# K/V weight units of one kind for two head groups, and V fills of 512 moving columns

## The chip, the cores and the metric

The kernel runs on all 8 cores of one Trainium2 chip. Each core works on 4 of the 32 sequences and nothing is exchanged between cores, so every core runs the same program on its own activations and the same weights. The metric is the device time of the slowest core, in microseconds (us); lower is better. The engines are PE (TensorE; PEld is its weight load), DVE (VectorE), ACT (ScalarE), POOL (GpSimd) and SP (SyncE, which issues most DMAs).

## The reference, cut to what matters

The reference is two models one after the other on `x` (32 x 64 x 256). The first is one layer with narrow heads (16 heads of 16): self attention, cross attention to `ctx`, MLP. The second has two cross-attention layers with wide heads (16 heads of 128) to the same `ctx`, and one MLP:

```python
qh = (q_in @ wq + bq).reshape(b, q_len, H, K)      # H = 16, K = 128
kh = (kv_in @ wk + bk).reshape(b, t, H, K)         # kv_in is ctx in both layers
vh = (kv_in @ wv + bv).reshape(b, t, H, K)
kh = jnp.concatenate([kh, broadcast(bias_k)], axis=1)
vh = jnp.concatenate([vh, broadcast(bias_v)], axis=1)
weights = softmax(einsum('bqhk,bthk->bhqt', qh, kh) / sqrt(K))
ctx = einsum('bhqt,bthk->bqhk', weights, vh).reshape(b, q_len, H * K)
return ctx @ wo + bo
```

K and V of the wide layers depend on `ctx` alone and not on `x`. So they can be computed at any time before they are used.

## The kernel before

A core has T = 256 tokens in NT = 2 halves of 128. Features of 256 are KD = 2 parts of 128. Weights come in 44 units of 128 x 1024 fp32 (512 KB). For each unit SP loads a `stage` buffer (5 of them), ACT copies it, rounded, to `ring_hi` (L516), and POOL (L471) or, for the five units in `LO_BY_DVE`, DVE (L654) writes the rest, `ring_lo = stage - ring_hi`. The ring has 9 slots. These two steps are a unit's "split". Every product is made of three fp32r matmuls (`three_halves`, L254: hi with hi, lo with hi, hi with lo), accumulated in a PSUM bank.

The 16 wide heads of a layer are 8 head groups of two, and g = 0 to 15 runs over the groups of both layers. A unit `("kv", g)` holds K and V weights of group g, 256 columns each. A **fill** is the work of PE into one of three PSUM banks `fill`, taken in turn:

- `K g`: keys of the two heads, transposed: weights stationary, the 256 tokens of `c` moving, 2 x 2 parts x 3 = 12 matmuls of 256 columns. ACT moves it out with the bias to `kT`, two activations (L574).
- `V g`: values by token: `c` stationary, weights moving, 2 token halves x 2 parts x 3 = 12 matmuls of 256 columns. DVE moves it out with the bias to `v` in one addition of 128 x 512 (L753).

A fill waits until the fill three before it in that bank has been moved out (`fill_free`).

What sets the order is one list, `STEPS`, written out by tables. All five engines go through the same list, and each does its part of every step in that order. `FILLS_BEFORE` says at which places K and V fills stand, and `SPLITS_BEFORE` where the splits stand. An engine never passes a step of its own that waits. The list of fills is one after the other: `K0 V0 K1 V1 V2 K2 K3 V3 ...` (`V_FIRST` names the groups that have V first).

The stages in the order of time: narrow self attention (to about 49.5 us), norm 1, narrow cross attention (55 to 82 us), norm 2, first MLP (88 to 100 us), norm 3, wide layer 0 (105 to 152 us), norm 4, wide layer 1 (156 to 202 us), norm 5, second MLP. Names in these: `E0` is the peak of scores (DVE, L726), with a shift by DVE in some, and the exponential (ACT, L551 or L557); `S0` and `T0` are the score matmuls (L900) and the transposes of probabilities (L910); `ctx0` turns the attention output into `ctxT_hi` (ACT, L564) and `ctxT_lo` (DVE, L744); `out0` projects it into `acc`, with the `hi` products first. A norm n is: DVE takes moments with the residual addition (L796, L623, L627, L631, in step `add`), POOL raises to the power (L481), DVE writes `z` (L661), PE turns it (L868) into two fill banks, and ACT (L529) and DVE (L672, L677) write `hT`. Fill steps stand between these.

Of the kernel before, what the change touches and what calls it, by code (L numbers as in the profile page):

```python
# [118 lines left out]
def placed(steps, items, before):  # L119
# [3 lines left out]
    for st in steps:  # L123
# [26 lines left out]
}  # L150
V_FIRST = {2, 7, 10, 15}

SPLITS_BEFORE = {
# [105 lines left out]
def build(nc, dram, out):  # L259
    with ExitStack() as ctx:  # L260
# [23 lines left out]
        kT_early = sb("kT_early", [P, KV_EARLY, 2, B, KEYS])  # L284
        v = [sb(f"v_{n}", [P, NT, 2 * HD1]) for n in range(KV_EARLY)]
        bk_rel = sb("bk_rel", [P, LAYERS * NH])
# [19 lines left out]
        kT = [kT_early[:, n, :, :, :] for n in range(KV_EARLY)] + [kT_late[:, n, :, :, :] for n in range(KV_SLOTS - KV_EARLY)]  # L306
        v += [sb(f"v_{n}", [P, NT, 2 * HD1]) for n in range(KV_EARLY, KV_SLOTS)]
        blocks = [sb(f"blocks_{n}", [P, 2, NT, P]) for n in range(2)]
# [110 lines left out]
        def _(sp):  # L419
# [6 lines left out]
            def load_bias_rows(chunk):  # L426
# [3 lines left out]
                if chunk >= 2:  # L430

                    sp.wait_ge(dve_took.sem, dve_took.after(("V", (chunk - 1) * BV_CHUNK - 1)))
                n = BV_CHUNK * 2 * HD1
# [19 lines left out]
            for n in range(6, len(UNITS)):  # L453
                load_unit(n)
                if chunk < LAYERS * PAIRS // BV_CHUNK and UNITS[n] == ("kv", chunk * BV_CHUNK - 1):
                    load_bias_rows(chunk)
                    chunk += 1
# [153 lines left out]
        def _(dve):  # L611
# [24 lines left out]
            def step(st):  # L636
# [172 lines left out]
        def _(pe):  # L809
# [40 lines left out]
            def step(st):  # L850
# [91 lines left out]
                elif kind in ("K", "Q"):  # L942
                    g = key[0]
                    u = ("kv", g) if kind == "K" else ("qo", g)
                    lo_wait(pe, u)
# [5 lines left out]
                    for odd in range(2):  # L951
                        last = columns(filled(st)[:, odd * T:(odd + 1) * T], c if kind == "K" else hT, u, odd * HD1, norm)
                    last.then_inc(full.sem, 1)
                elif kind == "V":
                    if key[0] in V_FIRST:
                        pe.wait_ge(c_lo.sem, c_lo.after("c"))
                        lo_wait(pe, ("kv", key[0]))
                    tokens(st, c, ("kv", key[0]), D).then_inc(full.sem, 1)
                elif kind == "S":
# [24 lines left out]
                elif kind == "PV":  # L984
                    g = key[0]
                    pe.wait_ge(T_taken.sem, T_taken.after(("T", g)))
                    pe.wait_ge(dve_took.sem, dve_took.after(("V", g)))
                    if g > 0:
                        pe.wait_ge(ctx_lo.sem, ctx_lo.after(("PV", g - 1, 1)))
                    for odd in range(2):  # L990
                        for t in range(NT):
                            first = odd * T + t * P
                            last = pe.matmul(C[:, first:first + P], v[g % KV_SLOTS][:, t, odd * HD1:(odd + 1) * HD1], blocks[g % 2][:, odd, t, :],  # L993
                                             start=True, stop=True)
# [127 lines left out]
```

## Time and profile before

| | us |
|---|---|
| median of 3 runs | 225.39 (222.96, 225.46, 225.39) |
| span of the profiled execution, slowest core (core 4) | 222.7 |
| spans of the other cores | 219.0 to 221.1 |
| PE busy | 201.2 (90%) |
| DVE busy | 142.3 (64%) |
| ACT busy | 136.7 (61%) |
| POOL busy | 105.6 (47%) |
| chain that ended last, share on PE | 61% |

Cores 3 and 4 have a stretch of half clock at about 39 to 42 us that the others do not have. The spans count from a core's first to its last instruction; the time of a run has what lies around it on top. PE is busy for 90% of the span, but the chain of work that ended last goes through PE for only 61% of it: in the norms and in the narrow attention it goes through DVE, ACT, POOL and DMA.

### The profile page before, as it was taken

To read this page: it belongs to the slowest core of one execution; us is meant where nothing else is said; L and a number is where in the kernel's file an instruction comes from. 1 tells how busy PE (TensorE), PEld (TensorE's weight loads), DVE (VectorE), ACT (ScalarE), POOL (GpSimd) and SP (SyncE) were. 2 spreads that over 40 slices of the span, in tenths; PEclk is the share of its full clock that TensorE was granted. 3 is DMA by queue.
4 is the path that set the end of the run, shared out by engine and by line. 5 is a ranking of instruction groups with operands and counts; after the bars stand their busy time and mean duration, and the time that the engine had idled before them with its cause. 6 is when DMAs were issued, how large, how long until landed. Compare 5 with 4: busy or idle time off the path is not lost.

```text
span 222.7 us, 4383 instructions; the slowest of 8 cores (219.0 to 222.7 us)
## 1 busy us (share of the span) xinstructions
PE 201.2 (90%) x1709; PEld 189.2 (85%) x1709; DVE 142.3 (64%) x331; ACT 136.7 (61%) x274; POOL 105.6 (47%) x62
## 2 busy tenths in 40 slices
PE   1786986998998998999999999999999999988994
PEld 1674975997987997998898999997999999887993
DVE  3182976458889677899465565618577656547681
ACT  2338239735476836975669867788536988751830
POOL 4355745951404183499504456438950268126400
PEclk9966799699999999999999999999999999999999
DMA  5993899400493235386810623225371232000001
GB/s 114 182 305 131 149 349 274 176 3 0 88 377 103 80 109 191 118 227 195 271 43 1 191 96 113 78 97 188 116 245 38 79 113 79 0 3 0 1 3 47
DMA packets 8437, 27.70 MB, mean 124 GB/s; under 512 B 928, under 2 KB 2144, under 8 KB 8416
## 3 DMA queue, kind: packets, MB, share of 16 engines
q1 hardware_dynamic: 8368, 27.39, 40.8%
q8 instruction: 14, 0.23, 0.4%
q14 instruction: 7, 0.06, 0.1%
q10 hardware_dynamic: 48, 0.02, 0.0%
HBM read 27.13 MB, written 0.28 MB: 123 GB/s over the span
## 4 chain that ended last, share of the span: by engine, by line
PE 61%; DMA 12%; ACT 9%; DVE 7%; POOL 5%; issue 2%; SPq 2%; DVEq 0%; ACTq 0%
PE fill L254 28%; PE acc L254 14%; PE C L993 7%; DMA heads<-in_cT 5%; DMA stage<-in_w_units 5%; POOL ring_lo L471 4%; PE S L972 4%; ACT ring_hi L516 3%; PE C L922 2%; PE fill L930 2%; ACT scores L557 2%; PE PT L982 1%; PE PT L910 1%; DVE z L661 1%; DMA bv_scratch<-bv_raw 1%
## 5 line engine op out<-in xcount | busy, mean ns | idle before, releaser
L471 POOL TENSOR_TENSOR ring_lo<-stage,ring_hi 128x1024 fp32r<-128x1024 f32 x39 | 94.4, 2435 | 91.4 <-ACT ring_hi L516 91.3
L516 ACT ACTIVATE ring_hi<-stage 128x1024 fp32r<-128x1024 f32 x44 | 45.8, 1062 | 11.2 <-DMA stage<-in_w_units 11.1
L254 PE MATMUL fill<-hT_hi,ring_hi 128*128 128x256 f32 x108 | 32.6, 306 | 3.2 <-POOL ring_lo L471 2.5
L254 PE MATMUL fill<-hT_hi,ring_lo 128*128 128x256 f32 x108 | 30.5, 287 | 0.0
L254 PE MATMUL fill<-hT_lo,ring_hi 128*128 128x256 f32 x108 | 29.1, 292 | 0.0
L777 DVE SCALAR_TENSOR_TENSOR ctxT_lo<-C,small_sb,ctxT_hi 128x256 fp32r<-128x256 f32 x32 | 14.0, 479 | 18.9 <-ACT ctxT_hi L595 18.9
L254 PEld LDWEIGHTS fill<-hT_hi,ring_hi 128*128 128x128 f32 x108 | 21.1, 196 | 5.0 <-POOL ring_lo L471 2.7
L574 ACT ACTIVATE kT_early<-fill,bk_rel 128x256 f32<-128x256 f32 x28 | 11.7, 471 | 18.2 <-PE fill L254 18.2
L254 PEld LDWEIGHTS fill<-hT_hi,ring_lo 128*128 128x128 f32 x108 | 21.2, 196 | 0.0
L254 PE MATMUL fill<-ring_hi,c_hi 128*128 128x256 f32 x68 | 20.8, 306 | 0.0
L254 PEld LDWEIGHTS fill<-hT_lo,ring_hi 128*128 128x128 f32 x108 | 20.2, 195 | 0.3
L254 PE MATMUL fill<-c_hi,ring_hi 128*128 128x256 f32 x68 | 20.1, 295 | 0.3 <-DVE v L753 0.3
L254 PE MATMUL acc<-ring_hi,ctxT_hi 128*128 128x256 f32 x72 | 19.8, 298 | 0.0
L254 PE MATMUL fill<-ring_lo,c_hi 128*128 128x256 f32 x68 | 19.5, 287 | 0.0
L254 PE MATMUL fill<-ring_hi,c_lo 128*128 128x256 f32 x68 | 19.4, 285 | 0.0
L254 PE MATMUL fill<-c_lo,ring_hi 128*128 128x256 f32 x68 | 19.2, 283 | 0.0
L254 PE MATMUL fill<-c_hi,ring_lo 128*128 128x256 f32 x68 | 19.2, 282 | 0.0
L254 PE MATMUL acc<-ring_lo,ctxT_hi 128*128 128x256 f32 x72 | 18.6, 280 | 0.0
L993 PE MATMUL C<-blocks,v 128*128 128x128 f32 x128 | 17.2, 277 | 1.2 <-ACT blocks L589 1.1
L993 PEld LDWEIGHTS C<-blocks,v 128*128 128x128 f32 x128 | 15.6, 191 | 1.8 <-ACT blocks L589 1.8
L576 ACT ACTIVATE q<-fill,small_sb 128x256 f32<-128x256 f32 x32 | 13.4, 470 | 5.1 <-PE fill L254 5.1
L589 ACT ACTIVATE blocks<-PT 64x256 f32<-64x256 f32 x32 | 12.0, 375 | 5.7 <-PE PT L982 5.5
(109 smaller groups left out, 493.4 us busy)
## 6 DMA issues: line engine op xcount, KB each, us to landing
stage<-in_w_units SPq DMA_DIRECT2D x44, 512.0 KB, 4.3
bv_rel<-bv_scratch SPq DMA_DIRECT2D x4, 512.0 KB, 6.1
rows_sb<-in_rows SPq DMA_DIRECT2D x1, 896.0 KB, 12.8
x_sb<-in_x SPq DMA_DIRECT2D x1, 256.0 KB, 2.7
heads<-in_cT SPq DMA_DIRECT2D x1, 256.0 KB, 11.9
out<-x_sb SPq DMA_DIRECT2D x2, 128.0 KB, 1.8
small_sb<-in_small SPq DMA_DIRECT2D x1, 188.0 KB, 3.7
masks<-in_masks SPq DMA_DIRECT2D x1, 160.0 KB, 10.7
```

What stands on the lines that cost most here:

```text
L254: done = pe.matmul(out, weights(a, part), moving(b, part), start=(first and n == 0), stop=(last and n == len(products) - 1))
L471: pool.tensor_tensor(lo[:, :], raw(key[0])[:, :], hi[:, :].bitcast(F32), ALU.subtract).then_inc(unit_lo[False].sem, 1)
L516: act.activation(unit(u)[0][:, :], raw(u)[:, :], ACT.Copy).then_inc(unit_hi.sem, 1)
L557: last = act.activation(to[:, b, i, :], s[:, b, i, :], ACT.Exp, bias=peak0[:, j, n:n + 1])
L574: last = act.activation(dst[:, odd, :, 0:SEQ], by_seq(src), ACT.Identity, bias=bk_rel[:, 2 * g + odd:2 * g + odd + 1])
L576: last = act.activation(dst[:, odd, :], src, ACT.Identity, bias=col("bq1", 2 * g + odd))
L589: last = act.activation(blocks[g % 2][part, :, :, part].rearrange("p e t q -> p t e q"), pt[part, :, :, :], ACT.Copy)
L777: dve.scalar_tensor_tensor(ctxT[g % CTX_SLOTS][1][:, odd, :], C[:, odd * T:(odd + 1) * T], col("xv1", 2 * g + odd), ctxT[g % CTX_SLOTS][0] ...
L922: last = pe.matmul(C[:, 0:2 * B * VW].rearrange("p (b i n) -> p b i n", b=2, n=VW)[:, :, i, :], probsT[j % 2][:, i * P:(i + 1) * P], v0[:, ...
L930: last = pe.matmul(filled(st)[:, b * SEQ:(b + 1) * SEQ], heads[:, p, b, :], const("ident2"), start=True, stop=True)
L972: last = pe.matmul(s_bank(st)[odd * SEQ:(odd + 1) * SEQ, b * KEYS:(b + 1) * KEYS], q[g % Q_SLOTS][:, odd, tok], kT[g % KV_SLOTS][:, odd, b ...
L993: last = pe.matmul(C[:, first:first + P], v[g % KV_SLOTS][:, t, odd * HD1:(odd + 1) * HD1], blocks[g % 2][:, odd, t, :], start=True, stop= ...
```

## The change

A unit now holds one kind for two groups: `("kk", n)` has K of groups 2n and 2n + 1, `("vv", n)` has V of them, 512 columns each. K fills are as before, 16 of them. A V fill is now `V n, t`: token half t of two groups, 2 parts x 3 = 6 matmuls of 512 moving columns. There are 16 of these as well, and DVE moves one out with one 128 x 512 addition, as before. The list of fills is now `K K V V K K V V ...`.

```diff
-V_FIRST = {2, 7, 10, 15}
-
-LO_BY_DVE = {("kv", 8), ("w2", 0, 0), ("kv", 9), ("kv", 11), ("qo", 12)}
+LO_BY_DVE = {("kk", 4), ("w2", 0, 0), ("vv", 4), ("vv", 5), ("qo", 12)}
...
-USES.update({("kv", g): (("V", g), ("K", g)) if g in V_FIRST else (("K", g), ("V", g)) for g in range(LAYERS * PAIRS)})
+USES.update({("kk", n): (("K", 2 * n), ("K", 2 * n + 1)) for n in range(LAYERS * PAIRS // 2)})
+USES.update({("vv", n): (("V", n, 0), ("V", n, 1)) for n in range(LAYERS * PAIRS // 2)})
...
-    fills = [st for g in range(LAYERS * PAIRS) for st in USES["kv", g]]
+    fills = [st for n in range(LAYERS * PAIRS // 2) for kind in ("kk", "vv") for st in USES[kind, n]]
...
-                    dve.tensor_tensor(v[g % KV_SLOTS][:, :, :], filled(st)[:, :].rearrange("p (t n) -> p t n", t=NT),
-                                      bias.unsqueeze(1).to_broadcast([P, NT, 2 * HD1]), ALU.add).then_inc(dve_took.sem, 1)
+                    dve.tensor_tensor(v[n % (KV_SLOTS // 2)][:, t, :], filled(st)[:, :], bias, ALU.add).then_inc(dve_took.sem, 1)
...
-                    tokens(st, c, ("kv", key[0]), D).then_inc(full.sem, 1)
+                    n, t = key
+                    if t == 0:
+                        lo_wait(pe, ("vv", n))
+                    w = unit(("vv", n))
+                    three_halves(pe, filled(st)[:, :], lambda h, j: c[h][:, j, t * P:(t + 1) * P],
+                                 lambda h, j: w[h][:, j * BANK:(j + 1) * BANK], range(KD)).then_inc(full.sem, 1)
...
-                    pe.wait_ge(dve_took.sem, dve_took.after(("V", g)))
+                    pe.wait_ge(dve_took.sem, dve_took.after(("V", g // 2, 1)))
```

`FILLS_BEFORE`, `SPLITS_BEFORE` and all other tables stay, so the 32 places of fills, the 44 places of splits, and which unit's two uses stand at which places are the same. What stands at a place differs at 16 of the 32: a place that had a V fill has a K fill or the reverse. A K fill is moved out by ACT and a V fill by DVE. So the change moves the moving-out steps between these two engines, at these places (fill before, fill now):

| place | before | now |
|---|---|---|
| self attention, about 28 us | V0 | K1 |
| self attention, about 32 us | K1 | V0,0 |
| ahead of `out0` of self | V2 | K2 |
| ahead of `z` of norm 1 | K2 K3 | K3 V1,0 |
| cross attention, about 62 us | V4 K5 | K5 V2,0 |
| between the two `ctx0` of cross | V6 | K7 |
| behind `out0` of cross | K7 | V3,1 |
| ahead of the first MLP | V8 | K9 |
| ahead of `z` of norm 3 | K9 V9 | V4,0 V4,1 |
| behind `z` of norm 3 | V10 | K10 |
| wide layer 0, behind `N` of group 0 | K11 V11 | V5,0 V5,1 |
| wide layer 0, end | V12 | K13 |
| ahead of the turn of norm 4 | K13 V13 | V6,0 V6,1 |
| wide layer 1, about 163 us | V14 V15 | K15 V7,0 |
| wide layer 1, about 171 us | K15 | V7,1 |

First place, ACT at the end of the narrow cross attention. `kT_early` rows are K fills moved out; the two `ring_hi` in a row are the splits of the MLP's units `w1, 0, 1` and `w2, 0, 0`; the `ctxT_hi` behind them feeds `out0`. Before:

```order
43 L574 ACTIVATE kT_early<-fill,bk_rel 128x4x64 x2
44 L516 ACTIVATE ring_hi<-stage 128x1024
45 L564 ACTIVATE ctxT_hi<-fill 128x256
46 L516 ACTIVATE ring_hi<-stage 128x1024 x2
47 L564 ACTIVATE ctxT_hi<-fill 128x256
48 L574 ACTIVATE kT_early<-fill,bk_rel 128x4x64 x4
49 L529 ACTIVATE hT_hi<-fill,small_sb 128x256 x2
50 L516 ACTIVATE ring_hi<-stage 128x1024
51 L605 ACT_TABLE_LOAD
```

and now:

```order
43 L573 ACTIVATE kT_early<-fill,bk_rel 128x4x64 x2
44 L515 ACTIVATE ring_hi<-stage 128x1024
45 L563 ACTIVATE ctxT_hi<-fill 128x256
46 L573 ACTIVATE kT_early<-fill,bk_rel 128x4x64 x2
47 L515 ACTIVATE ring_hi<-stage 128x1024 x2
48 L563 ACTIVATE ctxT_hi<-fill 128x256
49 L573 ACTIVATE kT_early<-fill,bk_rel 128x4x64 x2
50 L528 ACTIVATE hT_hi<-fill,small_sb 128x256 x2
51 L573 ACTIVATE kT_early<-fill,bk_rel 128x4x64 x2
52 L515 ACTIVATE ring_hi<-stage 128x1024
53 L604 ACT_TABLE_LOAD
```

The two activations of K7 have moved ahead of the two `ring_hi` and `ctxT_hi`, and those of K9 have come in between `hT_hi` and the `ring_hi` ahead of the table load of the MLP's gelu.

Second place, DVE at norm 1: the end of the moments and `z`. Before and now:

```order
56 L623 BN_STATS stats<-acc 128x6
57 L627 BN_AGGR mv<-stats 128x2
58 L631 TENSOR_SCALAR rstd<-mv 128x1
59 L661 TENSOR_SCALAR z<-acc,mv,rstd 128x256 x2
```

```order
55 L622 BN_STATS stats<-acc 128x6
56 L626 BN_AGGR mv<-stats 128x2
57 L630 TENSOR_SCALAR rstd<-mv 128x1
58 L753 TENSOR_TENSOR v<-fill,bv_rel 128x512
59 L660 TENSOR_SCALAR z<-acc,mv,rstd 128x256 x2
```

A V fill's moving-out now stands between the moments and `z`. Third place, DVE at norm 4, `z` and the turn. Before and now:

```order
198 L661 TENSOR_SCALAR z<-acc,mv,rstd 128x256 x2
199 L753 TENSOR_TENSOR v<-fill,bv_rel 128x512
200 L672 TENSOR_SCALAR fill<-fill,small_sb 128x256 x2
201 L677 TENSOR_TENSOR hT_lo<-fill,hT_hi 128x256 x2
```

```order
195 L660 TENSOR_SCALAR z<-acc,mv,rstd 128x256 x2
196 L753 TENSOR_TENSOR v<-fill,bv_rel 128x512 x2
197 L671 TENSOR_SCALAR fill<-fill,small_sb 128x256 x2
198 L676 TENSOR_TENSOR hT_lo<-fill,hT_hi 128x256 x2
```

Two V fills are moved out between `z` and the turn where there was one.

## Rows read from the trace of the kernel before

**Rows 1.** the cores' spans and clocks, slowest core

```profile
core 4: 222.7 us, clock 0.969
```

**Rows 2.** the chain of waits (start us, us, what)

```profile
58.45 0.86 PE S L900 x4
...
71.08 1.43 PE fill L254 x12
...
86.28 0.45 PE fill L868 x2
...
95.09 8.12 POOL ring_lo L471 x3
...
111.73 3.07 PE fill L254 x24
```

**Rows 3.** groups by shape: busy, mean ns of one, idle before

```profile
L516 ACT ACTIVATE ring_hi<-stage 128x1024 fp32r<-128x1024 f32 x44 | 45.8, 1062 | 11.2 <-DMA stage<-in_w_units 11.1
...
L753 DVE TENSOR_TENSOR v<-fill,bv_rel 128x512 f32<-128x512 f32 x16 | 10.9, 684 | 3.7 <-PE fill L254 3.7
```

**Rows 4.** timeline of ACT, end of the cross attention (start us, us, what)

```profile
77.27 1.99 ACT L516 ACTIVATE ring_hi<-stage 128x1024 fp32r<-128x1024 f32 x2
79.32 0.38 ACT L564 ACTIVATE ctxT_hi<-fill 128x256 fp32r<-128x256 f32 x1
```

**Rows 5.** timeline of DVE, the same stretch

```profile
78.48 0.69 DVE L753 TENSOR_TENSOR v<-fill,bv_rel 128x512 f32<-128x512 f32 x1 [0.65 <-PE fill L254]
79.30 1.31 DVE L654 TENSOR_TENSOR ring_lo<-stage,ring_hi 128x1024 fp32r<-128x1024 f32 x1
80.54 0.41 DVE L744 TENSOR_TENSOR ctxT_lo<-fill,ctxT_hi 128x256 fp32r<-128x256 f32 x1
```

**Rows 6.** timeline of ACT, start of the first MLP

```profile
87.87 1.05 ACT L516 ACTIVATE ring_hi<-stage 128x1024 fp32r<-128x1024 f32 x1
88.94 1.28 ACT L605 ACT_TABLE_LOAD   x1
90.23 0.81 ACT L605 ACTIVATE S<-fill,small_sb 128x256 f32<-128x256 f32 x2
```

**Rows 7.** timeline of DVE, end of the first MLP and norm 3

```profile
98.62 2.32 DVE L654 TENSOR_TENSOR ring_lo<-stage,ring_hi 128x1024 fp32r<-128x1024 f32 x1 [0.36 <-ACT ring_hi L516]
...
103.01 0.69 DVE L753 TENSOR_TENSOR v<-fill,bv_rel 128x512 f32<-128x512 f32 x1
103.75 1.06 DVE L661 TENSOR_SCALAR z<-acc,mv,rstd 128x256 f32<-128x256 f32 x2
```

**Rows 8.** timeline of norm 1, ACT and DVE

```profile
51.77 0.54 DVE L661 TENSOR_SCALAR z<-acc,mv,rstd 128x256 f32<-128x256 f32 x1
...
52.41 0.84 ACT L574 ACTIVATE kT_early<-fill,bk_rel 128x256 f32<-128x256 f32 x2 [0.60 <-PE fill L254]
...
52.52 0.54 DVE L661 TENSOR_SCALAR z<-acc,mv,rstd 128x256 f32<-128x256 f32 x1 [0.21 <-POOL rstd L481]
```

**Rows 9.** timeline of the cross attention, DVE and ACT

```profile
63.31 0.68 DVE L753 TENSOR_TENSOR v<-fill,bv_rel 128x512 f32<-128x512 f32 x1
...
65.80 0.70 DVE L718 TENSOR_TENSOR S<-S,masks 128x512 f32<-128x512 f32 x1 [0.48 <-PE S L900]
...
68.62 1.75 ACT L557 ACTIVATE scores<-S,peak 128x64 f32<-128x64 f32 x8
```

**Rows 10.** timeline of norm 4, DVE and PE

```profile
155.25 0.54 DVE L661 TENSOR_SCALAR z<-acc,mv,rstd 128x256 f32<-128x256 f32 x1 [0.20 <-POOL rstd L481]
155.71 0.68 DVE L753 TENSOR_TENSOR v<-fill,bv_rel 128x512 f32<-128x512 f32 x1
...
156.44 0.39 PE L254 MATMUL fill<-c_hi,ring_hi 128*128 128x256 f32 x1 [0.16 <-DVE v L753]
```

**Rows 11.** timeline of ACT in the self attention

```profile
34.82 0.83 ACT L574 ACTIVATE kT_early<-fill,bk_rel 128x256 f32<-128x256 f32 x2
35.53 1.75 ACT L557 ACTIVATE scores<-S,peak 128x64 f32<-128x64 f32 x8
```

More of the change, by code:

```diff
@@ L284, in build @@
         kT_early = sb("kT_early", [P, KV_EARLY, 2, B, KEYS])
-        v = [sb(f"v_{n}", [P, NT, 2 * HD1]) for n in range(KV_EARLY)]
+        v = [sb(f"v_{n}", [P, NT, BANK]) for n in range(KV_EARLY // 2)]
         bk_rel = sb("bk_rel", [P, LAYERS * NH])
@@ L306, in build @@
         kT = [kT_early[:, n, :, :, :] for n in range(KV_EARLY)] + [kT_late[:, n, :, :, :] for n in range(KV_SLOTS - KV_EARLY)]
-        v += [sb(f"v_{n}", [P, NT, 2 * HD1]) for n in range(KV_EARLY, KV_SLOTS)]
+        v += [sb(f"v_{n}", [P, NT, BANK]) for n in range(KV_EARLY // 2, KV_SLOTS // 2)]
         blocks = [sb(f"blocks_{n}", [P, 2, NT, P]) for n in range(2)]
@@ L430, in load_bias_rows @@
                 if chunk >= 2:
-                    sp.wait_ge(dve_took.sem, dve_took.after(("V", (chunk - 1) * BV_CHUNK - 1)))
+                    sp.wait_ge(dve_took.sem, dve_took.after(("V", (chunk - 1) * BV_CHUNK // 2 - 1, 1)))
                 n = BV_CHUNK * 2 * HD1
@@ L454, in _ @@
                 load_unit(n)
-                if chunk < LAYERS * PAIRS // BV_CHUNK and UNITS[n] == ("kv", chunk * BV_CHUNK - 1):
+                if chunk < LAYERS * PAIRS // BV_CHUNK and UNITS[n] == ("vv", chunk * BV_CHUNK // 2 - 1):
                     load_bias_rows(chunk)
@@ L943, in step @@
                     g = key[0]
-                    u = ("kv", g) if kind == "K" else ("qo", g)
+                    u = ("kk", g // 2) if kind == "K" else ("qo", g)
                     lo_wait(pe, u)
@@ L951, in step @@
                     for odd in range(2):
-                        last = columns(filled(st)[:, odd * T:(odd + 1) * T], c if kind == "K" else hT, u, odd * HD1, norm)
+                        last = columns(filled(st)[:, odd * T:(odd + 1) * T], c if kind == "K" else hT, u, (g % 2 * 2 * HD1 if kind == "K" else 0) + odd * HD1, norm)
                     last.then_inc(full.sem, 1)
                 elif kind == "V":
-                    if key[0] in V_FIRST:
-                        pe.wait_ge(c_lo.sem, c_lo.after("c"))
-                        lo_wait(pe, ("kv", key[0]))
-                    tokens(st, c, ("kv", key[0]), D).then_inc(full.sem, 1)
+                    n, t = key
+                    if t == 0:
[3 more added lines that the diff above has]
+                                 lambda h, j: w[h][:, j * BANK:(j + 1) * BANK], range(KD)).then_inc(full.sem, 1)
                 elif kind == "S":
@@ L992, in step @@
                             first = odd * T + t * P
-                            last = pe.matmul(C[:, first:first + P], v[g % KV_SLOTS][:, t, odd * HD1:(odd + 1) * HD1], blocks[g % 2][:, odd, t, :],
+                            last = pe.matmul(C[:, first:first + P], v[g % KV_SLOTS // 2][:, t, (g % 2 * 2 + odd) * HD1:(g % 2 * 2 + odd + 1) * HD1], blocks[g % 2][:, odd, t, :],
                                              start=True, stop=True)
@@ L1080, in unit_of @@
             return second[u[2] * F // 2:(u[2] + 1) * F // 2].reshape(NF // 2, P, D).transpose(1, 0, 2).reshape(P, UNIT)
-        layer, p = divmod(u[1], PAIRS)
+        layer, p = divmod(2 * u[1] if u[0] in ("kk", "vv") else u[1], PAIRS)
         wide = {n: l1[f"w{n}{layer + 1}"] for n in "qkvo"}
         first = p * 2 * HD1
-        if u[0] == "kv":
-            return np.concatenate([parts(wide["k"], first, 2 * HD1), parts(wide["v"], first, 2 * HD1)], axis=2).reshape(P, UNIT)
+        if u[0] in ("kk", "vv"):
+            return parts(wide[u[0][0]], first, 4 * HD1).reshape(P, UNIT)
         wo = wide["o"][first:first + 2 * HD1].reshape(2, P, D).transpose(1, 0, 2)
```

10 lines of the change are left out of this document (5 added, 5 removed).

## The prediction

> **What bounds the kernel now.** I read the page first: PE is busy for most of the span, yet the chain that ended last spends almost four tenths outside PE. So a gain on PE counts only in the stretches where PE ends the chain, and a delay on ACT or DVE counts wherever the chain goes through them. Then the chain of waits, in order of time, to see which stretches are which. In the two wide layers it is PE piece behind PE piece, with V fills among them: a pair of fills of 24 matmuls takes 3.07 us, a single fill of 12 takes 1.43 us in the cross attention [rows 2]. In the norms, in parts of the narrow attention and in the first MLP it is ACT, DVE and POOL; the longest such piece is three splits on POOL, 8.12 us, ahead of norm 3 [rows 2]. Last the timelines of ACT and DVE around each place where the change swaps a K fill for a V fill, because ACT moves out the one and DVE the other, and each goes through the list strictly in order.
>
> **The sum is made against the span** of the profiled execution, 222.7 us [rows 1]. The median of the runs shown is 225.39 us, 2.7 us more; I add the change of the span to the median.
>
> **Wider V fills: -0.8 us.** PE issues 6 matmuls of 512 columns for 12 of 256. No fp32r matmul of 512 columns is in the trace. One of 256 takes 1.43 / 12 = 0.119 us [rows 2], which is above its share of columns. The nearest row with twice the streaming is the fp32 score matmul of 256 columns: each of its 2 matmuls is two records, and 4 records take 0.86 us, 0.215 us each [rows 2]. I take 0.215, since that row is on the same array with a weight load per record: a V fill is then 6 x 0.215 = 1.29 us instead of 1.43, 0.14 less. The bounds: nothing, if 512 columns take 2 x 0.119; and 0.72 us less, if the weight loads set the pace and a wide matmul takes 0.119 too. Six V fills lie where the chain runs through PE and nothing else of the change happens: V0,1, V2,1, V5,0, V5,1, V7,0, V7,1. That is 6 x 0.14 = 0.84 us. The others sit in the stretches below or beside a longer wait.
> The trace shows 0.119 and 0.215 us for these two sizes of streaming. The Trainium skill ("TensorE: Matmul & The Clock Gate", section "Back-to-back issue gap") gives two figures for 512 columns: 216 ns for an isolated pair of matmuls, and about 131 ns in a sustained stream of weight loads and matmuls. By the first a fill takes 1.30 us and the term stays as it is; by the second it takes 0.79 us, an estimate from that page, and six fills would give back 3.8 us instead of 0.8. That second figure speaks for the rival on weight loads below.
>
> DVE has as many additions of the same size as before, 16 of 0.684 us [rows 3], and ACT as many pairs of 0.84 us [rows 8]. DMAs, splits, ring slots and their uses stay where they were, so SP and POOL lose or gain only by what happens ahead of them. What moves is the place of the moving-out:
>
> **Self attention: -0.3 us.** At about 32 us K1 becomes V0,0. ACT's pair of 0.83 us at 34.82 goes; the exponentials at 35.53 [rows 11] start up to 0.7 us earlier. DVE gets the addition instead, while it waits for scores anyway. The next split and the probabilities behind it take back more than half, since two splits with DMAs behind them do not move. I take 0.3 (bounds 0 and 0.7).
>
> **Norm 1: +0.9 us.** V1,0 now stands between the moments and `z` on DVE. The fill at its place is full at 52.41, when ACT takes it now [rows 8]; with the shorter V fill about 52.3. DVE then needs 0.68, so the first `z` starts at 53.0 instead of 51.77, and the second at 53.55 instead of 52.52 [rows 8]. That is +1.03, and PE, ACT and DVE follow the second `z`. The V1,1 fill behind the turn is 0.14 shorter. So +0.9 (bounds 0.7 and 1.1).
>
> **Cross attention, DVE: +0.6 us.** K5 comes first and V2,0 second at 61 to 64 us. DVE moves V4 out at 63.31 now; V2,0 is full only at about 64.4. Its peak, its shift and the next masks are queued behind it. The addition, peak and shift take 0.68 + 0.68 + 0.70, from 64.4 to 66.45, and the masks start there instead of at 65.80, after a wait of 0.48 that is used up [rows 9]. The next exponentials on ACT at 68.62 [rows 9], which wait for DVE's next peak, are late by the same 0.6.
>
> **End of the cross attention: +1.65 us.** This is the largest term. Between the two `ctx0` V6 becomes K7. Its fill is full at 78.48, when DVE takes it now [rows 5]. ACT does nothing for it today: it runs the two splits `w1` and `w2` at 77.27 and is ready for `ctxT_hi` at 79.32 [rows 4]. Now ACT waits at K7 until 78.48, moves it out (0.84, to 79.3), splits twice (1.99, to 81.3) and only then writes `ctxT_hi`: 2.0 us later. DVE's `ring_lo` of 1.31 at 79.30 waits for the second split, and `ctxT_lo` at 80.54 stands behind it [rows 5]: 82.57, 2.0 later as well. PE has 0.4 us in hand: the `lo` products need `ctxT_lo` at 80.95 at the latest, and they end the projection 0.83 us (7 x 0.119) after it, at 83.8 instead of 82.18. So +1.65 (bounds 1.2 and 2.0).
>
> **First MLP and norm 3: +1.5 us.** Behind the turn of norm 2 V8 becomes K9. Its fill starts when the turn ends at 86.73 and takes 1.43 [rows 2], so it is full at 88.16. ACT splits at 87.87 now [rows 6]; it will wait, move K9 out (0.84, to 89.0), then split, load the table and start gelu: all of it 1.1 late. DVE's chain of `gT` copies has no gap up to its split at 98.62, so that split of 2.32 starts about 1.0 late [rows 7], and POOL's three splits, which follow ACT's, 0.85 late [rows 2]. PE itself loses only some 0.3. Then `z` of norm 3 has two additions ahead of it instead of one. Now it goes 98.62, split to 100.94, moments to 103.01, V9 to 103.7, `z` at 103.75 [rows 7]. With the change: split from 99.62, moments to 104.1, V4,0 and V4,1 to 105.45, `z` at 105.5, which is +1.75. V10 no longer stands between `z` and the turn, which gives 0.2 back. So +1.5 (bounds 0.7, if the two delays cover each other, and 1.8).
>
> **Norm 4: +0.9 us.** K13 V13 becomes V6,0 V6,1, both behind `z` on DVE. The turn needs two banks and asks for both at its start; the second is now freed by DVE's addition of V6,0, behind the `z` that starts at 155.25: at 156.4, as V13's addition at 155.71 ends now [rows 10]. The turn then takes 0.87 us, twice the 0.45 of one half [rows 2], and the fill behind it starts at 157.3 instead of 156.44 [rows 10]. So +0.87 (bounds 0.6 and 1.0).
>
> The swaps not named cost nothing: K2 and K13 fall in gaps of ACT ahead of steps that wait for PE, V3,1 is moved out while POOL raises norm 2 to the power, V7,1 while ACT is the busy one. If that cover were gone, each would cost up to one 0.68.
>
> **The sum**: -0.8 - 0.3 + 0.9 + 0.6 + 1.65 + 1.5 + 0.9 = +4.45, say +4.5 us. The span becomes 227.2 and the median 225.39 + 4.5 = 229.9 us, 2.0% above before.
>
> **The rivals.**
> - *Half of it is absorbed* (0.22). At norm 3 `z` waits for POOL's power as well, which in the trace ends the same wait; if the MLP's lateness and the two additions cover each other the term is 0.7, and if the gaps of DVE in the cross attention swallow V2,0 that term is 0. Sum +4.5 - 0.8 - 0.6 = +3.1: 228.5 us. Against it: DVE's own queue ahead of `z` has no gap left in [rows 7].
> - *The weight loads set the pace* (0.07), the case that ends not slower. Then each V fill costs 6 x 0.119 = 0.71, 0.72 less than before: six fills give 4.3 instead of 0.8, and two more inside the stretches 1.2. +4.5 - 3.5 - 1.2 = -0.2: 225.2 us. It decides from the point where a wide matmul takes under about 0.13 us. For it: 256 columns take 0.119, more than half of the 0.215 of twice the streaming, so something besides the columns is in that time. Against it: the score matmuls have a weight load of the same size per record and still take 0.215.
> - *No gain and more stalls* (0.16): 512 columns cost 2 x 0.119, so the 0.8 is nothing, and one or two of the covered swaps cost 0.68 each. +4.5 + 0.8 + 0.7 = +6.0: 231.4 us.
> - My forecast has 0.55.
>
> **How the numbers follow.** The forecast alone, by the bounds of its terms, is 229.0 to 230.9. The range reaches down into the second case and up into the fourth: 227.0 to 232.0. A measurement of this kernel can tell about 2% from no change, that is 4.5 us, and the forecast lies right on that line. Half of the forecast's 0.55 and nearly all of the 0.16 are slower by over 2%, with a little more for terms I have not seen: 0.47. Faster by over 2% would need 4.5 us, more than any case gives: 0.03 for what I cannot see. The rest, 0.50, is within 2%.
>
> **What would show it.** In the profile of the changed kernel: V fills of 6 matmuls near 1.3 us; ACT idle for about a microsecond before the `kT` pair ahead of the two splits, and `ctxT_hi` behind them later against the `ctx0` matmuls by 2 us; the addition to `v` between `rstd` and `z` in norm 1 and two of them in norm 3; the turn of norm 4 in one piece, waiting for an addition to `v`. If `z` of norm 1 follows its power at once, or ACT's splits start before K7 is out, the reading of the order is wrong. If all stalls are there and the time is unchanged, PE gained much more per wide matmul than I take.

## The result, and the profile after

| | before | now |
|---|---|---|
| median of 4 runs, us | 224.29 (222.96 to 225.46) | 234.13 (231.27 to 234.96) |
| ratio, 95% interval | | 1.0333 (1.0276 to 1.0390) |
| span of core 4 in the profiled execution, us | 222.7 | 227.9 |

The change makes the kernel 3.3% slower, 7.5 us by the ratio; forecast were 4.5 us more (229.9), and at most 232.0. The ratio is of the undisturbed executions alone, which now took 231.27 and 233.47 us; the other two, 234.79 and 234.96, each have a core or two that ran longer at a lower granted clock, and the profiled execution is the first of them. Times 224.29 the ratio gives 231.8 us, just inside the range; with the 225.39 that the prediction started from it gives 232.9, just outside, and the median of all four lies above it.

The profiled execution now has its slowest core, core 0, at 233.0 us, with more stretches of half clock than the others. The readings below are of core 4, which before [rows 1] and now has one stretch of half clock between 30 and 200 us: before at 39 to 42 us, now at 83 to 86 us.

A table over all cores shows where the time went. It is worked out from the starts of DVE's residual additions (L796, now L795), which end each stage; each entry is the median over the eight cores, in us.

| stage | before | now | difference |
|---|---|---|---|
| start to the end of self attention | 47.4 | 46.7 | -0.7 |
| norm 1 and cross attention | 32.7 | 37.3 | +4.6 |
| norm 2 and first MLP | 18.6 | 20.5 | +1.9 |
| norm 3 and wide layer 0 | 51.5 | 52.5 | +1.0 |
| norm 4 and wide layer 1 | 50.2 | 50.9 | +0.7 |
| norm 5 and second MLP | 17.2 | 17.1 | -0.1 |

The sum is +7.4, and +8.1 without the first stage. The first stage is no sign of anything: it runs from 45.9 to 49.6 us between cores of the kernel before and from 44.2 to 49.9 now, while the other stages agree within 0.1 us between cores before. So experiments are read by stages; the whole times carry the scatter of the first.

The chain of waits of core 4 now (start us, us, what), answering to [rows 2]:

```profile
49.02 0.69 DVE v L753
49.72 0.46 DVE z L660
...
69.27 1.39 PE fill L253 x6
...
77.01 0.47 ACT kT_early L573
77.47 1.90 ACT ring_hi L515 x2
79.40 2.55 DVE ring_lo L653
81.95 0.35 DVE ctxT_lo L743
82.34 1.41 PE acc L253 x7
83.75 4.06 PE fill L253 x18
...
107.32 0.47 ACT kT_late L573
107.79 1.75 ACT ring_hi L515 x2
109.57 0.57 ACT hT_hi L528
```

From 77 to 84 us the chain is what the prediction names for K7: ACT moves K7 out, splits twice, then DVE splits and writes `ctxT_lo`. What it does not name is the size of two rows: DVE's split takes 2.55 us where [rows 5] has 1.31, and seven products take 1.41 us where the prediction has 0.83. A third piece, at 107 to 110 us, was in no step: K10 moved out ahead of two splits and `hT_hi`.

The end of the cross attention in the timelines of ACT, DVE, POOL and PE (start us, us, what, and idle before with what ended it), answering to [rows 4, 5]:

```profile
76.63 0.84 ACT L573 ACTIVATE kT_early<-fill,bk_rel 128x256 f32<-128x256 f32 x2 [1.10 <-PE fill L253]
77.36 2.00 ACT L515 ACTIVATE ring_hi<-stage 128x1024 fp32r<-128x1024 f32 x2
79.26 0.38 ACT L563 ACTIVATE ctxT_hi<-fill 128x256 fp32r<-128x256 f32 x1
```

```profile
79.40 2.55 DVE L653 TENSOR_TENSOR ring_lo<-stage,ring_hi 128x1024 fp32r<-128x1024 f32 x1 [3.41 <-ACT ring_hi L515]
81.88 0.41 DVE L743 TENSOR_TENSOR ctxT_lo<-fill,ctxT_hi 128x256 fp32r<-128x256 f32 x1
```

```profile
78.50 2.37 POOL L470 TENSOR_TENSOR ring_lo<-stage,ring_hi 128x1024 fp32r<-128x1024 f32 x1 [0.84 <-ACT ring_hi L515]
```

```profile
79.69 0.38 PE L253 MATMUL acc<-ring_hi,ctxT_hi 128*128 128x256 f32 x1 [0.59 <-ACT ctxT_hi L563]
...
82.34 0.39 PE L253 MATMUL acc<-ring_hi,ctxT_lo 128*128 128x256 f32 x1 [2.03 <-DVE ctxT_lo L743]
```

ACT waits 1.10 us for K7's fill, as forecast. POOL's split runs until 80.87, and DVE's, which becomes ready inside it, ends 1.08 us after that. PE waits 0.59 and then 2.03 us. The engines' busy time in the stretches that follow (stretch, us, then busy and count of PE, PEld, DVE, ACT, POOL, the granted clock, DMA), now:

```profile
80.00:83.00 3.00, 0.97 (x8) 0.76 (x7) 2.88 (x3) 0.00 (x0) 0.87 (x1) 0.99 0.47 152
83.00:87.00 4.00, 4.00 (x17) 3.42 (x17) 2.75 (x10) 0.00 (x0) 1.85 (x5) 0.58 0.46 180
```

and before:

```profile
80.00:83.00 3.00, 3.00 (x28) 3.00 (x27) 2.22 (x5) 0.00 (x0) 2.87 (x1) 1.00 0.55 167
83.00:87.00 4.00, 3.19 (x26) 2.78 (x25) 2.73 (x10) 2.03 (x5) 2.07 (x5) 1.00 0.75 260
```

Behind a stretch in which PE was busy for 0.97 of 3 us the granted clock fell to 1.2 GHz (0.58 is mostly the lower of the two levels), and it came back 3.4 us later. Seven of the eight cores have such a stretch starting at 81 to 86 us now, five of 3.4 us and two (0 and 6) of 6.8; before none has. On core 4 the last products and the fills behind them run in it.

Core 7 has the same waits and no half clock there, so it shows the stall without the clock. The end of `ctxT_lo` and the residual addition that follows the last product, on DVE of core 4 before, core 4 now and core 7 now:

```profile
80.54 0.41 DVE L744 TENSOR_TENSOR ctxT_lo<-fill,ctxT_hi 128x256 fp32r<-128x256 f32 x1
82.29 0.43 DVE L796 TENSOR_TENSOR acc<-acc,x_sb 128x256 f32<-128x256 f32 x1 [0.75 <-PE acc L254]
```

```profile
81.88 0.41 DVE L743 TENSOR_TENSOR ctxT_lo<-fill,ctxT_hi 128x256 fp32r<-128x256 f32 x1
83.86 0.43 DVE L795 TENSOR_TENSOR acc<-acc,x_sb 128x256 f32<-128x256 f32 x1 [0.98 <-PE acc L253]
```

```profile
82.50 0.41 DVE L743 TENSOR_TENSOR ctxT_lo<-fill,ctxT_hi 128x256 fp32r<-128x256 f32 x1
84.16 0.43 DVE L795 TENSOR_TENSOR acc<-acc,x_sb 128x256 f32<-128x256 f32 x1 [0.65 <-PE acc L253]
```

From the end of `ctxT_lo` to the addition it is 1.34 us before, 1.57 on core 4 now and 1.25 on core 7. So half clock adds 0.3 us to this stage on core 4. On cores 1, 2, 3 and 5 it begins at about the end of the projection or behind it, and their stage is 37.3 us like core 7's: on these five cores the +4.6 us holds nothing of the clock. It costs them behind it: the stage of norm 2 and the MLP is 20.5 us on four of them and 19.5 on core 7.

The K and V fills by shape (busy us, mean ns):

```profile
L253 PE MATMUL fill<-ring_hi,c_hi 128*128 128x512 f32 x32 | 13.6, 424 | 0.0
...
L753 DVE TENSOR_TENSOR v<-fill,bv_rel 128x512 f32<-128x512 f32 x16 | 10.8, 686 | 6.5 <-PE fill L253 6.5
```

The mean of one counts its latency too. The spacing is in the chain: 1.39 us for the six of V2,1, 0.232 us each, where twelve of 256 columns took 1.43 [rows 2]. A V fill gained 0.04 us, not 0.14.

### The profile page after: what moved, and what is told of

The parts are those of the page before. It is cut to its first block, busy times and chain, and to the rows that moved or that the text cites. A ratio compares the mean times of both kernels' runs of the same rounds, so it can differ in the third digit from the quotient of the medians.

```text
span 233.0 us, 4195 instructions; the slowest of 8 cores (225.5 to 233.0 us)
## 1 busy us (share of the span) xinstructions
PE 202.7 (87%) x1613; PEld 185.9 (80%) x1613; DVE 144.1 (62%) x331; ACT 136.5 (59%) x274; POOL 105.2 (45%) x62
## 4 chain that ended last, share of the span: by engine, by line
PE 68%; ACT 9%; DVE 9%; DMA 8%; issue 2%; POOL 1%; SPq 1%; DVEq 0%; ACTq 0%
PE fill L253 35%; PE acc L253 16%; DMA stage<-in_w_units 7%; PE C L994 6%; ACT ring_hi L515 4%; PE S L973 3%; PE C L921 2%; ACT scores L556 2%; PE PT L909 1%; PE PT L983 1%; DVE v L753 1%; PE fill L929 1%; DVE ring_lo L653 1%; DMA bv_scratch<-bv_raw 1%; POOL ring_lo L470 1%
## 5 line engine op out<-in xcount | busy, mean ns | idle before, releaser
L253 PE MATMUL fill<-hT_hi,ring_hi 128*128 128x256 f32 x108 | 33.3, 312 | 4.7 <-POOL ring_lo L470 3.2
L253 PE MATMUL fill<-hT_hi,ring_lo 128*128 128x256 f32 x108 | 31.2, 292 | 0.0
L253 PE MATMUL fill<-c_hi,ring_hi 128*128 128x256 f32 x68 | 21.2, 311 | 2.0 <-issue 1.5
L253 PEld LDWEIGHTS fill<-hT_hi,ring_lo 128*128 128x128 f32 x108 | 21.7, 201 | 0.0
L253 PE MATMUL acc<-ring_hi,ctxT_hi 128*128 128x256 f32 x72 | 20.3, 303 | 0.6 <-ACT ctxT_hi L563 0.6
L253 PE MATMUL fill<-c_hi,ring_lo 128*128 128x256 f32 x68 | 19.5, 287 | 0.0
L994 PE MATMUL C<-blocks,v 128*128 128x128 f32 x128 | 17.2, 277 | 1.2 <-ACT blocks L588 1.1
L253 PE MATMUL acc<-ring_hi,ctxT_lo 128*128 128x256 f32 x72 | 15.6, 294 | 2.0 <-DVE ctxT_lo L743 2.0
L753 DVE TENSOR_TENSOR v<-fill,bv_rel 128x512 f32<-128x512 f32 x16 | 10.8, 687 | 10.1 <-PE fill L253 10.1
L253 PEld LDWEIGHTS fill<-c_hi,ring_hi 128*128 128x128 f32 x68 | 13.4, 197 | 2.9 <-issue 1.7
```

Source lines behind the costliest of these rows:

```text
L253: done = pe.matmul(out, weights(a, part), moving(b, part), start=(first and n == 0), stop=(last and n == len(products) - 1))
L753: dve.tensor_tensor(v[n % (KV_SLOTS // 2)][:, t, :], filled(st)[:, :], bias, ALU.add).then_inc(dve_took.sem, 1)
L994: last = pe.matmul(C[:, first:first + P], v[g % KV_SLOTS // 2][:, t, (g % 2 * 2 + odd) * HD1:(g % 2 * 2 + odd + 1) * HD1], blocks[g % 2][: ...
```

## Experiments

The theory after the result: the moved steps cost what they cost by their place in the queues of ACT and DVE; the width of the V fills is worth nothing; and at K7's place there are two extra costs, a DVE split that shares its time with POOL's and the fallen clock. Rivals: the units themselves or the wide matmul cost something, or the clock alone is at fault. Stages are given by their times in us and their differences from before or from the changed kernel ("now"), in the order of the table above from the second on. Of a line of a table the diffs show only the entries that change, and `...` stands for lines left out.

### Is it the width?

```diff
-                    three_halves(pe, filled(st)[:, :], lambda h, j: c[h][:, j, t * P:(t + 1) * P],
-                                 lambda h, j: w[h][:, j * BANK:(j + 1) * BANK], range(KD)).then_inc(full.sem, 1)
+                    for i in range(2):
+                        last = three_halves(pe, filled(st)[:, i * D:(i + 1) * D], lambda h, j: c[h][:, j, t * P:(t + 1) * P],
+                                            lambda h, j: w[h][:, j * BANK + i * D:j * BANK + (i + 1) * D], range(KD))
+                    last.then_inc(full.sem, 1)
```

> The changed kernel with each V fill made of 12 matmuls of 256 columns again (two halves of 256 columns of the same unit), everything else as changed: units, order, moving-out. Theory 1 (the width gives next to nothing, the order of the fills costs the time): the fill grows from the 1.39 us measured in the changed kernel to 1.43, so 16 fills cost 0.3 to 0.6 us more, and the kernel stays 3 to 4% slower than before. Theory 2 (the prediction's figure, 0.14 us per fill): 0.8 to 1.5 us more than the changed kernel. Theory 3 (wide matmuls themselves slow something): faster than the changed kernel by over 1 us.

Measured: 233.73 us, ratio to before 1.0416 (1.0323 to 1.0510), the changed kernel's 1.0333 within it. Stages from the second on 37.4, 20.5, 52.7, 51.0 and 17.1: 0.1, 0, 0.2, 0.1 and 0 above now. The rows of its V fills by shape:

```profile
L253 PE MATMUL fill<-c_hi,ring_hi 128*128 128x256 f32 x68 | 21.2, 311 | 1.2 <-issue 0.7 <-ACT kT_early L573 0.5
```

By the stages the wide matmuls are worth about 0.4 us over the whole kernel, half of it in wide layer 0. The slowdown is not theirs, and the gain is too small for the whole time to show it.

### Is it the units, or the places?

The units and wide fills stay, but the list of fills takes K and V in nearly the old order (K9 stands where V8 stood, since units come in pairs). Each letter takes the next fill of K or of V. The units by DVE have the same numbers in the order of units as before:

```diff
-    fills = [st for n in range(LAYERS * PAIRS // 2) for kind in ("kk", "vv") for st in USES[kind, n]]
+    orders = ("KVKV", "VKKV", "KVKV", "KVVK", "KKVV", "VKKV", "KVKV", "KVVK")
...
-LO_BY_DVE = {("kk", 4), ("w2", 0, 0), ("vv", 4), ("vv", 5), ("qo", 12)}
+LO_BY_DVE = {("kk", 4), ("w2", 0, 0), ("vv", 4), ("qo", 1), ("qo", 12)}
```

What is left out builds the list from `orders`, and loads the bias rows of `v` behind other units to suit it.

> The new units and the 512-column V fills, but K and V fills stand at the places where before had fills of that kind, except two (K9 stays ahead of the first MLP, V4,0 ahead of z of norm 3). ACT and DVE then do what they did before but for these. Theory 1 (the order costs the time): the delays of norm 1, of both parts of the cross attention and of norm 4 go, which is 0.9 + 0.6 + 3.4 + 0.5 + 0.7 = 6 of the 8 us found in the stages; within 1% of before, 224 to 227 us, and no half clock near 83 us. Theory 2 (the wide fills or the units of one kind cost it): still 2% or more slower than before.

Measured: 225.51 us, ratio 1.0028 (0.9987 to 1.0069). Stages 32.5, 19.5, 51.8, 50.1, 17.2: against before -0.2, +0.9, +0.3, -0.1, 0, and no half clock near 83 us on any core. So 7.2 of the 8.1 us behind the first stage are the places of K and V. The +0.9 stands at the place where V8 has become K9, which gives that term by itself. The other that still differs is the second addition to `v` ahead of `z` of norm 3, where K9 stood; it stands in the stage with +0.3.

### Is it K7 ahead of two splits?

```diff
 # SPLITS_BEFORE
-    ("ctx0", CROSS, 1): 2,
+    ("K", 7): 2,
```

> The changed kernel with one entry of the table of splits moved: the two splits that stand behind K7 now stand ahead of it, so that ACT does them before it waits for K7. Theory 1 (the waits of ACT at K7 and of DVE's split behind it, plus the half clock that PE's idle time brings, are the largest term): the stretch from V2,1 to the end of the projection shrinks from 14.5 us to about 11.2, PE keeps the full clock at 83 us, and the time falls by 3 to 4.5 us to about 229 to 230. Theory 2 (the split on DVE is slow for another reason and stays at 2.5 us): it falls by under 1.5 us.

Measured: 228.92 us, ratio 1.0155 (1.0069 to 1.0242). Stages 34.1, 19.5, 52.5, 50.9: against now -3.2 and -1.0, and nothing behind that. The splits of DVE and POOL in its timeline:

```profile
81.24 1.30 DVE L653 TENSOR_TENSOR ring_lo<-stage,ring_hi 128x1024 fp32r<-128x1024 f32 x1 [1.47 <-ACT ring_hi L515]
```

```profile
79.07 5.74 POOL L470 TENSOR_TENSOR ring_lo<-stage,ring_hi 128x1024 fp32r<-128x1024 f32 x2 [8.86 <-ACT ring_hi L515]
```

So the splits behind K7 hold 4.2 of the 8.1 us. DVE's split, ready close to the end of POOL's first, takes 1.30 us again; POOL's two take 5.74 together, a microsecond more than 2 x 2.37. No core shows half clock near 83 us.

### The reverse: K between the two `ctx0` of the kernel before

```diff
-V_FIRST = {2, 7, 10, 15}
+V_FIRST = {2, 6, 7, 10, 15}
```

> The kernel before with V6 and K6 exchanged, so that a K fill stands between the two ctx0 of the cross attention as in the changed kernel; units, widths and all other places are those of before. Theory 1 (that place alone makes the largest stall): the stage from the first to the second projection grows from 32.7 by about 3 to 3.6 us, the clock falls to half near 83 us, and the time is 3.5 to 4.5 us above before, about 1.5 to 2% slower. Theory 2 (it takes the units of one kind or the wide fills as well): within 1 us of before.

Measured: 229.3 us, ratio 1.0167 (1.0057 to 1.0278), which is slower but not clear of 2%. The stage of the cross attention is 36.5, +3.8 over before, and the medians of all later ones are those of before. The same split as in the changed kernel:

```profile
81.86 2.55 DVE L654 TENSOR_TENSOR ring_lo<-stage,ring_hi 128x1024 fp32r<-128x1024 f32 x1 [3.41 <-ACT ring_hi L516]
```

```profile
80.96 2.37 POOL L471 TENSOR_TENSOR ring_lo<-stage,ring_hi 128x1024 fp32r<-128x1024 f32 x1 [2.48 <-ACT ring_hi L516]
```

One swap in the old kernel, with old units and narrow V fills, makes the stall, the 2.55 and a stretch of half clock on seven cores, starting at 77 to 85 us. The eighth, core 1, has no half clock there, and its stage is 35.8 us, +3.1: that is the stall alone, and core 7 of the changed kernel has 37.27 - 32.69 - 0.90 - 0.63 = 3.05 for it, with what norm 1 and V2,0 measured taken off. On six of the other seven half clock begins ahead of the end of the projection and makes the stage 36.5. Together with e3, which takes the same stall out of the changed kernel, this shows the place of a K fill ahead of the two splits as the cause of the largest part.

### The split on DVE

Now `("w2", 0, 0)` is split by POOL instead of DVE, and K7 stays where it is:

```diff
-LO_BY_DVE = {("kk", 4), ("w2", 0, 0), ("vv", 4), ("vv", 5), ("qo", 12)}
+LO_BY_DVE = {("kk", 4), ("vv", 4), ("vv", 5), ("qo", 12)}
```

> The changed kernel with the split of unit w2,0,0 done by POOL instead of DVE. Theory 1 (DVE's split, held up to 2.55 us by POOL's split beside it, stands ahead of ctxT_lo and holds up the projection): ctxT_lo follows ctxT_hi within 0.5 us, the stage from the first to the second projection shrinks from 37.3 to about 34.8 us, and what POOL takes over costs up to 1 us of it in the MLP or norm 2, where POOL's power stands behind its splits: 1 to 2.5 us faster than the changed kernel. Theory 2 (ACT's wait at K7 alone is the stall): that stage shrinks by under 1 us.

Measured: 231.4 us, ratio 1.0284 (1.0214 to 1.0353). Stages 35.1, 20.0, 52.5, 50.9: against now -2.2 and -0.5, with no half clock near 83 us. The second is not the 1.0 of e3, since POOL now ends its second split at 81.72, 1.9 us into the stage of norm 2, and its power for that norm stands behind: `z` starts 3.43 us after the first residual addition (79.82 to 83.25), in e3 2.88 (84.17 to 87.05). Its POOL, and the same two splits in the kernel before, where DVE's split stands beside them:

```profile
76.98 4.74 POOL L470 TENSOR_TENSOR ring_lo<-stage,ring_hi 128x1024 fp32r<-128x1024 f32 x2 [0.83 <-ACT ring_hi L515]
```

```profile
77.12 5.75 POOL L471 TENSOR_TENSOR ring_lo<-stage,ring_hi 128x1024 fp32r<-128x1024 f32 x2 [7.93 <-ACT ring_hi L516]
```

Two POOL splits with no DVE split beside them take 4.74 us, 1.0 less than the 5.75 of before and the 5.74 of e3. The price of the meeting is about one DVE split, paid by one or the other of the two engines.

### The clock

28 transposes on PE that nobody reads, ahead of the projection, so that they and the fill and products behind them take up the hole ahead of the last products:

```diff
 WARM_BEFORE = {
+    ("out0", CROSS): 28,
```

> The changed kernel with 28 transposes into the unused bank PT ahead of the projection of the cross attention, where PE stands idle from about 78.9 to 82.3 us. They compute nothing. Theory 1 (the idle time makes the granted clock fall to half at 81 to 86 us, and that costs PE about 0.6 us in the projection and 0.5 in norm 2): the clock stays full from there on in nearly all cores, the stages from the first projection to the end of the MLP take 56.7 to 57.0 us instead of 57.8, and the time falls by about 1 us. Theory 2 (the clock is a by-product and its half stretch lies beside waits): the clock stays full and the stages are as long as before the edit.

Measured: 231.79 us, ratio 1.0301 (1.0231 to 1.0371). Stages 37.3, 19.5, 52.5, 50.9: the first of them as now, the next -1.0. The busy time of core 4, with the columns as above:

```profile
80.00:83.00 3.00, 3.00 (x27) 2.87 (x25) 1.68 (x1) 1.55 (x3) 2.38 (x1) 1.00 0.52 175
83.00:87.00 4.00, 4.00 (x26) 3.54 (x25) 3.28 (x9) 0.00 (x0) 0.25 (x2) 1.00 0.69 187
```

PE is busy for the whole stretch and the granted clock stays at 2.4 GHz on all cores, so the hole is what costs the clock: 1.0 us in the stage of norm 2 and the MLP, the same as K7's move brought there, and the same as core 7 of the changed kernel has less than its neighbours without any edit. The median of the stage of the cross attention did not get shorter, as there was nothing in it to give back: half clock lengthens it only on cores 0, 4 and 6 of the changed kernel (39.6, 37.6 and 38.0 us, core 0 with a stretch at 72 us besides), and here all eight have 37.2 or 37.3. The clock is one part of the loss, not all of it.

### K9 and K10

```diff
 # SPLITS_BEFORE
-    ("ctx0", CROSS, 1): 2,
+    ("K", 7): 2,
-    ("up", 0, 0): 1,
+    ("K", 9): 1,
-    ("turn", 3): 2,
+    ("K", 10): 2,
```

> As e3, and in the same way one split ahead of K9 (first MLP) and two splits ahead of K10 (norm 3). Theory 1: ACT's chain into gelu starts 1.1 us earlier, and hT_hi of norm 3 no longer waits for K10 and two splits: 0.5 to 1.2 us less than e3, about 228.5 us. Theory 2 (norm 3 is set by the two additions to v on DVE alone): no less than e3, within 0.3 us.

Measured: 227.98 us, ratio 1.0133 (1.0063 to 1.0203). Stages 34.1, 19.2, 51.7, 50.9: against the kernel with K7 alone 0, -0.3, -0.8, 0. K10 ahead of two splits is worth the 0.8; K9 ahead of one gives back 0.3 only. What is left over before is 1.4 in the cross attention (norm 1 and V2,0), 0.6 in the MLP, 0.2 and 0.7.

### Norm 1

```diff
+    fills[4:8] = [("V", 1, 0), ("K", 2), ("K", 3), ("V", 1, 1)]
```

> The changed kernel with the four fills around norm 1 in the order V1,0 K2 K3 V1,1, so that two K fills stand ahead of z of norm 1 as in the kernel before. Theory 1 (the addition to v ahead of z costs 0.9 us there): the stage from the first to the second projection is 36.4 us instead of 37.3, and the time falls by 0.9. Theory 2 (the addition fits beside POOL's power): no change in that stage.

Measured: 233.34 us, ratio 1.0370 (1.0310 to 1.0429), so no gain in the whole time. The stages are 37.0 and 20.1, against now -0.3 and -0.4. The first is 36.4 on core 2, whose DVE is:

```profile
46.94 0.16 DVE L631 TENSOR_SCALAR rstd<-mv 128x1 f32<-128x1 f32 x1
47.01 0.54 DVE L661 TENSOR_SCALAR z<-acc,mv,rstd 128x256 f32<-128x256 f32 x1
```

`z` follows the moments at once, and the expected 0.9 is there in full on the core whose clock is least disturbed (0.983). On the others the half clock begins ahead of the end of the projection, so part of the gain shows in this stage and part in the next: the two together are 56.8 or 56.9 us on cores 2 to 7, where cores 1 to 5 of the changed kernel have 57.8. Cores 0 and 1 have half clock for 6.8 us at 83 us and take 58.1 and 58.0 us, so that all of the gain is gone there, and they are the two slowest cores. A gain of this size ahead of a hole on PE is not safe.

### Is there a version that beats both?

The old kinds (e2) with `("K", 9): 1` for `("up", 0, 0): 1`; then the same with two groups of transposes in the self attention, where on some cores a stretch of half clock begins at 31 to 39 us:

```diff
 WARM_BEFORE = {
+    ("T0", SELF, 1): 8, ("T0", SELF, 2): 9,
```

> As e2, with the split of w2,0,1 moved ahead of K9, so that ACT does it before it waits for that fill. Theory 1 (ACT's wait at K9 is what makes the second projection to the MLP's end 19.5 us instead of 18.6 in e2): that stage shrinks by 0.6 to 0.9 us, and the time is 0.5 to 1 us below e2, level with before. Theory 2: no change in that stage.

Measured: 224.81 us, ratio 0.9994 (0.9952 to 1.0037). The stage of the MLP is 19.2, 0.3 under e2 where 0.6 to 0.9 was expected: K9 is moved out ahead of gelu still, and DVE's split behind the MLP takes 2.65 us beside POOL's on core 2, where it took 2.32 before. The next stage is as in e2, with two additions ahead of `z`.

> As e9, with 8 and 9 transposes into the unused bank PT in the two places of the self attention where PE waits for scores, at about 31 and 36 us. They compute nothing. Theory 1 (the half clock of some cores at 31 to 44 us follows from PE's idle time there and sets which core is the slowest): fewer cores show it, the first projection is reached at 44.5 to 47 us by more of the cores, and the slowest core and the time fall by 1 to 3 us, to 221.5 to 224. Theory 2 (the half clock there comes from the earlier waits for DMAs, or the transposes are too few): no change of the first stage, 224 to 225.5.

Measured: 223.35 us, ratio 0.9908 (0.9878 to 0.9937). It looked like a gain, so its parts were taken apart, with the transposes alone on the kernel before, and both again side by side:

> The kernel before with the same 8 and 9 transposes in the self attention as e10, and nothing else. Theory 1 (what e10 gained is the clock of the first stage, and the new units with wide fills bring nothing of their own): 1 to 2 us below the kernel before, as e10, so that the change has no part in the gain. Theory 2 (the gain of e10 needs the new units): level with before, and e10 about 2 us faster than this.

> The kernel of e10 once more, on the same chip and against the same runs of before as e11. If the units and the wide fills bring nothing, the two lie within 0.4 us of each other; if the wide fills bring what the stages show (32.5 for 32.7 and 50.1 for 50.2 us, against 0.6 and 0.3 us lost in the two middle stages), this one is 0.3 to 1 us slower.

Measured: 223.74 us, 0.9956 (0.9918 to 0.9994), for the kernel before with transposes; 223.57 us, 0.9959 (0.9919 to 0.9998), for the new units with them. In both no core has half clock between 25 and 100 us. The two are the same in their whole times: the 0.4%, small as it is with an interval that ends at 0.9994, is the transposes', and the new units and wide V fills bring nothing that the time shows. By stages they gain 0.2 in the cross attention and 0.1 in wide layer 1, and lose 0.6 at K9 and 0.3 in wide layer 0. The 0.9% did not come again in its size.

## Why the prediction was right and where it was not

The direction was right, and so was the mechanism at most of the places: a moved-out fill delays what stands behind it on its engine. The sum was 3 us short of the 7.5 measured, with two costs left out and one sign wrong. That 231.8 us lies inside the range at all is in part luck, since its upper end was drawn for another case, gainless V fills and swaps that are no longer covered; it was not drawn for a longer split or a fallen clock. By its own steps, read on core 4 from one end of a step to the next in both chains (the first row from e1 and from the spacing above, the last from the stages):

| step | forecast | measured |
|---|---|---|
| wide V fills | -0.8 | -0.1 to -0.4 |
| self attention | -0.3 | not separable |
| norm 1 | +0.9 | +0.90 |
| V2,0 in the cross attention | +0.6 | +0.63 |
| end of the cross attention | +1.65 | +3.4 (+3.1 on core 7, without half clock) |
| first MLP and norm 3 | +1.5 | +2.8 |
| norm 4 | +0.9 | +0.7 |

- **Wide V fills: the size was wrong.** I took 0.215 us for a matmul of 512 columns from the fp32 scores; it is 0.232, near 2 x 0.119, the bound "nothing" that I had written beside it. What the Trainium skill gives ("TensorE: Matmul & The Clock Gate", section "Back-to-back issue gap") is 216 ns isolated and about 131 ns sustained: the trace lies 7% above the first, and the second is seen nowhere here. Of the rivals "No gain and more stalls", with 512 columns at 2 x 0.119, had this right.
- **Norm 1, V2,0 and norm 4: right.** In norm 1 DVE waits for the fill, adds, and only then writes `z`; in norm 4 the turn waits for the pair of additions in one piece:

```profile
49.02 0.69 DVE L753 TENSOR_TENSOR v<-fill,bv_rel 128x512 f32<-128x512 f32 x1 [0.51 <-PE fill L253]
49.63 0.99 DVE L660 TENSOR_SCALAR z<-acc,mv,rstd 128x256 f32<-128x256 f32 x2
```

```profile
160.68 0.63 PE L867 MATMUL fill<-small_sb,z 128*128 128x128 f32 x4 [1.52 <-DVE v L753]
```

- **The end of the cross attention: the mechanism was right, the term about half its size.** The wait for K7 makes the start of DVE's split later by 1.9 us (79.30 - 71.08 = 8.22 us behind the start of the fill at 71 us before, 79.40 - 69.27 = 10.13 behind the start of V2,1 now), as forecast with 2.0. Then DVE's split takes 1.24 more. PE did not have the 0.4 in hand that I took: the seven last products are 0.83 us by their spacing, but from the end of `ctxT_lo` to the addition it was 1.34 before and is 1.25 on core 7, so that only 0.1 comes back. Half clock adds 0.3 on core 4. 1.91 + 1.24 - 0.1 = 3.05 without half clock, and with it 3.4, as measured. I carried a duration of 1.31 us to a new time without asking what POOL did at that time. The row was there: [rows 7] has a DVE split of the same size at 2.32 us, while POOL's three run [rows 2]. That the price depends on when DVE's split starts within POOL's is shown by e3 (late in it: 1.30) and e7 (early: 2.55).
- **First MLP and norm 3: two things were missed.** One is the clock: e5 and e3 both take 1.0 off the stage of norm 2 and the MLP, and core 7 now has that 1.0 less. The other is K10, which the table of places had "behind `z` of norm 3" and which I counted as a relief, since V10 leaves DVE there. It is moved out by ACT ahead of the splits and of `hT_hi`, and e4 gives back 0.8. The two additions ahead of `z` and K9 were in the sum; K9's share is the +0.9 of e2, of which e9 recovers a third, and that of the additions is the +0.3 of e2: together 1.2, under the 1.5.
- **Self attention** stays open. That stage differs by several us between cores of one execution, and no run separates 0.3 us in it.
- **The clock was in no step.** I costed the hole of 2 us ahead of the last products only as waiting. On seven of eight cores it costs again behind itself, because what follows is PE work at half clock.
- **The chances** rested on the same sum. They gave 0.50 to within 2% and 0.47 to slower by over 2%, and the measured interval, 2.8% to 3.9%, is the less likely of the two. 1.65 at the end of the cross attention had a bound of 2.0 on top where [rows 7] would have given 3.0 (2.0 + 2.32 - 1.31), and the fall of the clock had no place in any of the cases.

## What to carry to other kernels

When a step is moved in a strict queue, check not only what waits behind it, but what runs on the other engines at the new time: the duration of a split on DVE here depends on the overlap with POOL's, and a row of it in that company was in the trace already. A hole on PE should be costed twice, as the wait and as the PE work behind it at half clock. And when a variant looks better, run its parts apart on the old kernel: here the gain belonged to transposes that have nothing to do with the change. When a stage's median does not move, look at the cores one by one: here the one core without half clock gave the price of the stall by itself.

## What the runs showed of the hardware

- DVE's split and POOL's do not run together. Two POOL splits take 4.74 us alone (e6) and 5.74 or 5.75 with one of DVE's beside them, in e3 and before; a DVE split is 1.21 us with no split of POOL's beside it (e6), 1.30 when it comes late in POOL's and 2.55 when early, ending 1.08 us behind it. This is what the Trainium skill says ("SBUF — State Buffer", section "SBUF: two separate sides"): a DVE operation with two SBUF inputs and a GpSimd one take a shared pair of ports exclusively, and the other waits for the whole instruction. The trace agrees: what one engine saves the other pays, 1.0 to 1.3 us each time.
- A matmul of 512 columns in fp32r, with a weight load of its own, takes 0.232 us in a row of six, one of 256 takes 0.119. So width saves 0.04 us in a fill of 1.43.
- Waits of 0.59 and 2.03 us on PE, 0.6 us of work between them, were followed by half clock for 3.4 us on five cores, for 6.8 on two and by none on one; with transposes on PE ahead of the hole (e5) no core fell to 1.2 GHz there.
